# Graph attention: second picks of the hottest tiles on TensorE, neighbour lists cut by a sorting network

**Profile.** The page is one execution under the profiler, slowest core; times in us unless marked ns, Lnnn a source line. Parts: engine busy times, 40 slices in busy tenths (PEclk is TensorE's granted clock), DMA queues, the critical chain, the costliest instruction groups (busy, mean ns, idle before and its releaser), DMA issues. The chain is left out here.

```text
span 5215.3 us, 49297 instructions
## 1 busy us (share of the span) xinstructions
PE 3667.5 (70%) x16004; PEld 1596.0 (31%) x16004; DVE 3813.6 (73%) x6354; ACT 844.8 (16%) x2430; POOL 3205.7 (61%) x3145
## 2 busy tenths in 40 slices
PE   1800246555555524999997799878988899879997
PEld 0400112212222211444443344333433344333443
DVE  4699477666666634666664888879887888879987
ACT  0100010000000005777773100010000100010000
POOL 5200326777777774344442677767777677767777
PEclk9999678878787767999997899989999999989998
DMA  9993364444444427999996544444444444444443
GB/s 370 408 417 127 82 171 150 140 136 132 131 137 130 130 61 143 214 218 219 215 217 137 159 142 133 133 127 137 136 129 129 137 135 130 136 131 138 143 134 100
DMA packets 364047, 846.90 MB, mean 162 GB/s; under 512 B 100487, under 2 KB 178029, under 8 KB 363613
## 3 DMA queue, kind: packets, MB, share of 16 engines
q0 software_dynamic: 140752, 316.84, 27.6%
q1 hardware_dynamic: 173646, 436.97, 23.5%
q10 hardware_dynamic: 49392, 89.94, 5.5%
HBM read 601.13 MB, written 242.36 MB: 162 GB/s over the span
## 5 line engine op out<-in xcount | busy, mean ns | idle before, releaser
L2365 PE MATMUL c_wide<-c_choice,c_parts 128*128 128x512 fp8e4 x8232 | 1879.8, 387 | 277.6 <-DVE c_odd L2450 136.6
L2239 POOL DMA_INDIRECT c_ring<-table,near x1288 | 1286.3, 999 | 448.0 <-issue 316.9
L2365 PEld LDWEIGHTS c_wide<-c_choice,c_parts 128*128 128x128 bf16 x8232 | 798.6, 99 | 1329.3 <-DVE c_odd L2450 195.8
L2450 DVE TENSOR_TENSOR c_even<-c_even,c_wide 128x1024 f32<-128x1024 f32 x672 | 815.3, 1213 | 7.2 <-DVE c_far L2528 1.3
L2450 DVE TENSOR_TENSOR c_odd<-c_odd,c_wide 128x1024 f32<-128x1024 f32 x644 | 781.4, 1213 | 53.4 <-PE c_wide L2365 50.8
L1514 PE MATMUL a_wide<-a_choice,a_parts 128*128 128x512 fp8e4 (+1 forms) x2058 | 492.3, 389 | 370.1 <-DVE a_hidden L1597 350.6
L1393 POOL DMA_INDIRECT a_ring<-table_a,near x430 | 463.3, 1077 | 288.5 <-issue 115.8
L1939 PE MATMUL b_agg<-b_mass,b_h_row 128*128 128x512 f32 (+1 forms) x1372 | 558.4, 557 | 100.7 <-DMA b_mass<-masks 100.6
L1889 ACT ACTIVATE b_mass<-b_onehot,mask_r 128x128 f32<-128x128 bf16 x2058 | 605.7, 388 | 123.7 <-DVE b_onehot L1960 79.7
L1859 POOL DMA_DIRECT2D b_mass<-masks x343 | 298.1, 920 | 448.2 <-ACT b_mass L1889 432.1
L1400 POOL DMA_INDIRECT masks<-a_value,a_cell x430 | 485.8, 1130 | 131.1 <-issue 130.8
(11 more groups left out here) (342 smaller groups left out, 2925.2 us busy)
## 6 DMA issues: line engine op xcount, KB each, us to landing
c_choice<-chosen SPq DMA_DIRECT2D x196, 896.0 KB
masks<-n_zeros SPq DMA_DIRECT2D x196, 784.0 KB, 7.9
b_mass<-masks POOLq DMA_DIRECT2D x343, 448.0 KB, 12.9
a_pick_row<-picks ACTq DMA_DIRECT2D x343, 256.0 KB, 3.8
chosen<-a_choice SPq DMA_DIRECT2D x49, 896.0 KB, 4.9
c_ring<-table,near POOLq DMA_INDIRECT x1288
c_source<-table SPq DMA_DIRECT2D x28, 448.0 KB, 5.5
a_ring<-table_a,near POOLq DMA_INDIRECT x430, 4.5
```

What stands on the lines that cost most here:

```text
L2239: pool.indirect_dma_start(ring[:, at + j, :], None, table1[layer % 2], bass.IndirectOffsetOnAxis(of_u[:, j:j + 1], 0)).then_inc(landed[n % ...
L2365: last = pe.matmul(wide[q][:, lo_c:hi_c], parts[:, s, part, :], choice[e][:, s % CHUNK, lo_c:hi_c], start=(part == 0), stop=(part == 2))
L2450: dve.tensor_tensor(side[:, :], side[:, :], found, ALU.max).then_inc(taken, 1)
```

**Starting point.**

| | us |
|---|---|
| median of three runs | 5220.53 |
| the profiled execution | 5217.05 |
| its span, first to last instruction | 5215.3 |
| TensorE busy | 3667.5 |
| VectorE busy | 3813.6 |
| ScalarE busy | 844.8 |
| GpSimd busy | 3205.7 |

**Computes.**

```python
edge_index = jnp.stack([src, dst])
h = maximum(layernorm(x), 0)
x = x + L0(h, edge_index)          # attention over neighbours
h = maximum(layernorm(x), 0)
x = x + L1(h, edge_index)          # four layers of segment_max
# L0: row, col = edge_index
h2 = relu(xc @ W1[:d] + xn @ W1[d:] + b1)       # xc = x[row], xn = x[col]
mask = sigmoid(h2 @ W2 + b2)[:, 0]              # one weight per edge
w = mask / (segment_sum(mask, row)[row] + 1e-9)
agg = segment_sum(w[:, None] * xn, row)
out = relu(where(deg > 0, 0.5*x + 0.5*agg, x) @ Wl + bl)
# L1, four times: h = relu(where(isneginf(m), 0, m) @ W + b + h @ R), m = segment_max(h[src], dst)
```

**Patch.**

1. Lists. The codes of all 49 tiles are laid out as 64 places of 50 lanes (int16) and sorted along the places by a bitonic network of tensor_tensor minimum and maximum. The first code of each source tile is replaced by `EMPTY_CODE`, what is left is counted, a second sort brings the rest to the first 32 places, and that is the list. match_replace and max are gone, and the step stands ahead of `pick`.
2. Capacities. `CAP` is now what `CAP_LEFT` was, for the attention too; its listed neighbours of hot tiles come from `near_left`.
3. Attention. The 128 columns of second picks go through `select`, `take`, `dot` and the masks, which end in `mask_2`. `A_LAG` goes from 5 to -16 with a least step of 4, `A_EARLY` = 30 lets GpSimd gather earlier, the ring has 35 places, and `find_cells` stands before the first step, on 49 x 12 places at once. The loads of `w2` stand before those of `own_b`.
4. Messages. For the 49 hot blocks a second one-hot (`heat_twice`), seven more multiplications on ScalarE into `extra`, and an addition on VectorE two blocks later (`add_extra`), for which GpSimd's DMA waits.

```diff
+HOT_CAP = (11, 9, 8, 8, 7, 7, 7)
+CAP = tuple(HOT_CAP[u // RANGE] if u % RANGE == 0 else CAP_BY_RANK[rank_of_place(u)] for u in range(TILES))
-CAP_LEFT = tuple(HOT_CAP[u // RANGE] if u % RANGE == 0 else CAP[u] for u in range(TILES))
...
+            sorted_by = [sb(f"n_sorted{q}", [P, BLOCK, LANES], I16) for q in range(2)]
...
+                def compare(src, dst, length, gap, first, both=True):
+                    listed.wait()
+                    if length == BLOCK:
+                        a, b = [src[:, 0:first, :].rearrange("p (m w j) t -> p m w (j t)", w=2, j=gap)[:, :, w, :]
+                                for w in range(2)]
...
+                        listed.did(dve.tensor_tensor(lo, a, b, ALU.min))
+                        if both:
+                            listed.did(dve.tensor_tensor(hi, a, b, ALU.max))
+                        return
+                    for d in range(2):
...
+                        listed.did(dve.tensor_tensor(lo, a, b, ALU.max if d else ALU.min))
+                        listed.did(dve.tensor_tensor(hi, a, b, ALU.min if d else ALU.max))
+                def sort_codes(at, first):
+                    length = 2
+                    while length <= BLOCK:
+                        gap = length // 2
+                        while gap:
...
+                            at, gap = 1 - at, gap // 2
+                        length *= 2
+                    return at
+                def count_left(at):
+                    listed.did(dve.tensor_scalar(seen[0][:, :, :].rearrange("p t n -> p n t"), sorted_by[at][:, :, 0:TILES],
+                                                 float(EMPTY_CODE), None, ALU.is_lt))
+                    listed.did(dve.tensor_reduce(load[:, :], seen[0][:, :, :], AX.X, ALU.add))
...
+                listed.did(dve.tensor_copy(sorted_by[0][:, :, 0:TILES], code[:, :, :].rearrange("p t n -> p n t")))
+                at = drop_first_of_tile(sort_codes(0, BLOCK))
+                count_left(at)
+                list_left(sort_codes(at, NEAR))
                 for s in range(TILES):
                     pick(s)
...
-                for pair in range(0, TILES, 2):
...
-        A_RING, A_FLOWS, A_LAG, A_BEHIND, A_PICKS = 38, 10, 5, 5, 6
+        A_RING, A_FLOWS, A_LAG, A_BEHIND, A_PICKS = 35, 10, -16, 5, 6
+        A_FIRST, A_EARLY = 4, 30
-        WEIGHED_AT = tuple(reduced_at(CAP, u, A_LAG) for u in range(TILES))
+        WEIGHED_AT = tuple(max(A_FIRST, reduced_at(CAP, u, A_LAG)) for u in range(TILES))
...
-                        if g >= A_RING and g % 2 == 0:
-                            pool.wait_ge(taken, allowed_at(CAP, g, 0))
+                        if g >= A_RING and g % 2 == 0 and allowed_at(CAP, g, A_EARLY) > 0:
+                            pool.wait_ge(taken, allowed_at(CAP, g, A_EARLY))
...
-                    dve.tensor_tensor(hidden[n % A_HIDDEN][:, :], wide[n % 2][:, 0:RCOLS],
-                                      minus_bt[:, a * RCOLS:(a + 1) * RCOLS], ALU.max).then_inc(taken, 1)
+                    dve.tensor_tensor(hidden[:, n % A_HIDDEN, :], wide[n % 2][:, 0:WCOLS],
+                                      minus_bt[:, a, :], ALU.max).then_inc(taken, 1)
...
+                    if k in TWICE:
+                        pool.wait_ge(extra_added, TWICE.index(k) + 1)
                     pool.dma_start(flat[e], masks[u * P:(u + 1) * P, cb * RCOLS:(cb + 1) * RCOLS],
...
+                        for c in range(RANGE):
+                            last = act.mul(extra[:, c, :], onehot_2[:, c, :],
+                                           mask_2[:, u // RANGE, cb * RANGE + c:cb * RANGE + c + 1])
...
+                def add_extra(k):
+                    i = TWICE.index(k)
+                    dve.wait_ge(weighed_made, k + 1)
+                    dve.wait_ge(rest_weighed, k + 1)
+                    dve.wait_ge(extra_made, i + 1)
+                    dve.tensor_tensor(mass[k % M_RING][:, :, :], mass[k % M_RING][:, :, :], extra[:, :, :], ALU.add
+                                      ).then_inc(extra_added, 1)
```

More of the change, by code:

```diff
@@ L1036, in _ @@
                 own.did(dve.tensor_scalar(far, far, 0.0, None, ALU.max))
+                own.wait()
+                hot_far = far.rearrange("p (a c) -> p a c", c=RANGE)[:, :, 0]
+                own.did(dve.tensor_scalar(hot_far, hot_far, slow[:, :], None, ALU.mult))
+                own.wait()
+                own.did(dve.tensor_tensor(hot_far, hot_far, hot_left[:, :], ALU.add))
                 own.wait()
@@ L1543, in turn_masks @@
                         pe.wait_ge(masks_copied, 2 * a + h)
-                    for c in range(count):
+                    for c in range(count + (first + count == RANGE)):
                         last = pe.transpose(mask_turned[:, c, :], mask_t[:, (first + c) * P:(first + c + 1) * P],
@@ L1738, in gnn @@
         SUMS_AT = 8
+        EXTRA_LAG = 2
+        TWICE = tuple(k for k in range(BLOCKS) if k % TILES % RANGE == 0)
         EMBED_AT, JOIN_AT = 21, 34
@@ L2046, in gnn @@
         RING = 56
-        LEFT_FIRST = tuple(sum(CAP_LEFT[0:u]) for u in range(TILES))
         AHEAD_BY, FREE = 2, 16
```

298 lines of the change are left out of this document (153 added, 145 removed).

**Estimate beforehand.** The attention was taken as bound by GpSimd's DMA count, plus about 91 us of standstill. Lists -33, tile counts +1, attention -226, messages +20 sum to -238 on 5217.05: 4979, predicted as 4982 us; range 4910 to 5090.

**Effect.** New time over old: 0.9531, so faster.

The changed kernel takes **4974.15 us** (median of 4 runs, 4970.03 to 4984.15), the kernel before 5220.11 us on the same chip; the ratio is 0.9531, with a 95% interval of 0.9515 to 0.9548. Predicted were 4982 us. The profiled execution has a span of 4970.1 us, 245.2 less than before.

A forecast was written before the change was run, and what follows sets the result against it.

The forecast's parts named there:

- Lists: Cutting neighbour lists on VectorE: 149 us removed, 116 added by the sorting network and its surroundings, net -33 us.
- the strided count: In the lists, counting what is left: 15.8 us at 5.05 ns per element; the skill's rate gave 3.4 us.
- Rival (a): Lists: sorting runs at one element per cycle, +37 us instead of -33, kernel 5052 us; chance 0.10.
- Attention: Attention stretch: 758 GpSimd DMAs instead of 860 and both standstills gone, 1301 to 1075 us, -226.
- The two prices of a DMA: Attention: 1067 us if the 126 us excess belongs to DMAs (1.407 each), 1081 if to comparisons (1.26 each plus 126).
- Cover: Attention: VectorE busy 836 us plus 131 waiting for TensorE, 967, below 1075, leaving 100 us of cover.
- (c): Attention: TensorE binds at clock 0.5, stretch 1220 us instead of 1075, kernel 5127 us; chance 0.08.
- (d): Attention: weighing early ties VectorE and GpSimd into one chain, stretch 1935 us, kernel 5842, slower than before; chance 0.04.
- lower bound of 1040 us: Attention: the stretch's lower bound, 1040 us, with three quarters of the DMAs' excess gone; upper bound 1120.
- Messages: Message stretch: +5 us for the first block and 2.5 in each of six later ranges, +20; bounds 0 and +70.
- The first block's +5: Messages: the first block has no lead; 2.1 us of multiplications, 1.1 of addition and two further blocks, +5 us.
- Rival (b): Messages: the queue binds, each of 49 waits on the addition shows in full, +192 us, kernel 5154; chance 0.12.

The follow-up runs named there:

- experiment 8: Changed kernel with the lists' count written in one run and six test operations added behind the picks; one execution, 4992.12 us.
- experiment 4: Changed kernel with the attention's 343 comparisons made by ScalarE as two activations each instead of by VectorE; 4899.97 us, ratio 0.9395 to the kernel before.
- experiment 5: Changed kernel without the store of each tile's last weight, 49 of 758 indirect DMAs left out; 4918.04 us, ratio 0.9439 to the kernel before.
- experiment 9: Kernel before with only the attention's new order (cells first, A_LAG -16, A_FIRST 4, A_EARLY 30), still 860 DMAs; 5140.79 us, ratio 0.9867.
- experiment 3: Changed kernel with the attention's old order (A_LAG 5, A_EARLY 0), cells still found first, 758 DMAs; 5019.05 us, ratio 0.9624 to the kernel before.
- experiment 7: Changed kernel with embed after block 20 and, in the messages, ScalarE multiplying 5 columns instead of 6; 4952.09 us, ratio 0.9499 to the kernel before.
- experiment 1: Changed kernel with TensorE's closing product of a message range after block 17 instead of 14; ratio 0.9521 to the kernel before.

**Why the prediction was right, point by point.**

**Lists, -48 instead of -33.** The step was right and one term mis-sized. What was added takes 100.9 us (180.46 to 281.37), not 116. Of the 15 us, 8.6 are the strided count: 7.2 instead of 15.8, because the one row at hand, 343 elements from f32, was taken as the price of a strided write, where the source here is int16 (experiment 8). The 3.4 us that the prediction had worked out from the Trainium skill were too low by as much as the row was too high in ratio. The two sorts take 42.6 and 37.5, in all 80.1 instead of 84, since neighbours of a step overlap (0.49 us from start to start, 0.57 each); I had taken only 4 us for that. The final list, 2.5 instead of 4.1. Rival (a), the slow sort, would have shown as operations of 1.0 us: they take 0.57.

**Tile counts, +0.9** for +1.

**Attention, -233.5 instead of -226.** GpSimd's DMA count was the bound, and is (experiments 4 and 5). Its busy time fell by 117.6, the gaps of 102 DMAs by 30.6, the standstills by 85. The two prices of a DMA that I held against each other gave 1067 and 1081. The total came out at the first, 1067.5, but the reason given for it is wrong: the excess belongs to the comparisons and the weighing and not to the DMA, which experiment 4 shows and experiment 5 confirms. That the total is so near is in part luck: over 0.96 us the excess was 104 us and not 124 as before the change, and by the right price of 1.26 the stretch would else have come out some 20 us longer. Why it fell is not settled: beside `compare` and `take` together a DMA has a mean of 1.09 us, before 1.21, and in experiment 5 1.14. When in a comparison a DMA starts decides how long it takes; that this is how the two engines' rhythms met is a guess. That the standstills go was right, and what they are worth depends on the kernel: 70 to 87 us alone (experiment 9), 49 as the last step (experiment 3). Cover: VectorE was busy 847 (836 predicted) and waited 132 for TensorE (131 predicted); the difference lies in `compare` at 791 instead of 763 ns, held up by the DMAs in turn (814 ns where a DMA was under way at its start, up to 979, and 762 elsewhere). Rivals (c) and (d) fall: TensorE's granted clock rose from 0.77 to 0.88, with TensorE busy 71% of the stretch instead of 53%, and VectorE's waits for rows fell by 230 us instead of growing into a chain. The forecast's lower bound of 1040 us was called three quarters of the excess gone; by its own prices (955 us, and 126 of excess) that would be 987, and 1040 leaves two thirds of it standing. The measured stretch lies above both.

**Far rows, +4**, which I had at 0: the first message DMA follows its gathers 4 us later. It was not followed up.

**Messages, +26.5 instead of +20.** The size was near, which is luck: the path named is not the one that set it. I had put +2.5 per range on ScalarE and on the waits for `extra_added`, by way of message DMAs for which TensorE waits, and named as the sign a wait on DMA b_mass some 20 us above today's. Without the long first one these waits are 9.9 us against 9.6; the buffers took up the rest. Per range it is 5.4 us (mean 120.1 against 114.7), and 3 of them are TensorE's wait for `emb_t`, about 1 its slower clock behind it and 0.8 message DMAs: the second one-hot had been counted as work on an engine with gaps, but not as work in front of `embed` in block 21, and VectorE's waits for `extra` had not been counted at all. ScalarE's load does take part, as supposed, but mostly through VectorE (experiment 7). The first block's +5 is not there; up to its closing sums the first range was 4.4 us shorter. Rival (b), each wait in full, falls with 192 against 26.5.

**Max layers.** No effect to be told from the differences between executions.

**The sum.** -245 us in the trace against -238: the lists and the attention gained 15 and 7 us more than forecast, and the messages, the far rows and the max layers took back 17. The total is nearer than its terms.

**What to carry to other kernels.**

Before an engine's work is moved or shortened, look at what its operations do to a GpSimd that issues indirect DMAs: where these are the bound, 343 comparisons off VectorE gave more (68 us) than 49 DMAs fewer (51). An added operation on an engine with gaps, and a wait that comes with it, still delay whatever stands behind them in order; look for the one thing there that another engine waits for, and change its place by one. When an edit gives the time that was forecast, look whether the wait that was to go has gone. A row of another type is a weak price: measure a strided form with its own source type.

**What the hardware showed that was not expected.**

- A strided 2-byte write took 2.3 ns per element from int16, 4.5 to 4.9 from f32, at steps of 128 and 256 bytes alike; a strided 4-byte write of `record` took 2.24 from f32 (L636, 5384 ns for 2401) and 1.20 from int16 (L703, 1876 for 1568). The Trainium skill (VectorE: DVE Perf Modes, Mode 1×) has one element per cycle for any stride; only the 4-byte write from int16 came near that (the prediction's row without a step has 1.06 ns per element), the 2-byte writes took two to five times as long. A reduction of int16 that reads with a step of 98 bytes takes twice as long as one that reads in a run (6876 against 3422 ns).
- TensorE's clock can fall in a run of small matmuls of 128 columns without a standstill: in four of six ranges of experiment 1 pairs go from 0.49 to 0.80 us on the way, in one of them after 4.2 us. After a wait of 5.2 us they take 0.79 from the first in all six ranges of the changed kernel, after 2.2 us, in the kernel before, from the second to the sixth pair.
- A GpSimd DMA that starts inside a VectorE operation with two inputs in SBUF is held as well: 36 of them inside one tensor_tensor form have a mean of 1.54 us (experiment 4), against 0.96 inside `take`.
- Two activations of 1024 elements on ScalarE, 1.15 us each, do a comparison of 0.79 us on VectorE at no cost to the end, on an engine that was busy 52 of 1067 us in the attention.
